# A vision-transformer block in one kernel: half 0 of the batch projected by column tiles straight into the layout of its scores, and row- and column-tiled attention

**Profile.** One profiled execution on the slowest core, in us unless ns is written; L12 is line 12 of the kernel. 1 busy time (PEld: TensorE's weight loads), 2 busy tenths in 40 slices (PEclk: granted clock), 3 DMA queues, 4 the chain that ended last, 5 costly groups with the idle time before them and its releaser, 6 DMA issues.

```text
span 89.0 us, 1461 instructions
## 1 busy us (share of the span) xinstructions
PE 78.4 (88%) x516; PEld 60.9 (68%) x516; DVE 52.1 (59%) x144; ACT 44.2 (50%) x89; POOL 17.5 (20%) x22
## 2 busy tenths in 40 slices
PE   4999698979979799979899979699999999699970
PEld 3778367548748489856886958377676888378850
DVE  4947662338786728537814248972365888694710
ACT  0854769768647673574346464739644272400000
POOL 7811492002349910000000000000523000000000
PEclk9999999999999999999999999999999999999999
DMA  1999900160270000001100002000000000010001
GB/s 21 327 388 419 401 7 0 44 135 1 61 118 7 0 0 4 7 4 30 30 0 0 7 0 45 15 0 0 0 0 0 7 0 0 0 60 0 0 0 60
DMA packets 4330, 4.89 MB, mean 55 GB/s; under 512 B 1634, under 2 KB 3426, under 8 KB 4196
## 3 DMA queue, kind: packets, MB, share of 16 engines
q1 hardware_dynamic: 3892, 4.19, 15.4%
q10 hardware_dynamic: 432, 0.62, 2.3%
HBM read 3.48 MB, written 0.27 MB: 42 GB/s over the span
## 4 chain that ended last, share of the span: by engine, by line
PE 53%; DVE 17%; ACT 10%; DMA 8%; SPq 4%; issue 4%; ACTq 0%; DVEq 0%
PE PS L1153 14%; DMA qkv_c<-qkv_f 8%; PE PS L909 5%; PE PS L1026 5%; SPq L348 4%; PE PS L1107 4%; PE PS L1005 3%; ACT lnv L461 3%; ACT rstd L464 2%; DVE mx L691 2%; DVE prob L696 2%; PE PS L954 2%; PE PS L1141 2%; PE PS L927 2%; PE PS L963 2%
## 5 line engine op out<-in xcount | busy, mean ns | idle before, releaser
L1153 PE MATMUL PS<-hsc,weo_s 128*128 128x260 f32 x56 | 14.0, 382 | 0.0
L832 DVE TENSOR_TENSOR hsc<-hid,PS 128x520 f32<-128x520 f32 x14 | 9.4, 692 | 4.5 <-PE PS L1141 4.5
L1153 PEld LDWEIGHTS PS<-hsc,weo_s 128*128 128x128 f32 x56 | 9.9, 190 | 2.0
L909 PE MATMUL PS<-zeros 128*128 128x256 f32 (+1 forms) x30 | 9.8, 457 | 1.2 <-DVE zeros L601 1.2
L1026 PEld LDWEIGHTS PS<-v,probT 65*65 65x65 f32 x128 | 8.5, 139 | 3.0 <-ACT probT L522 2.6
L1026 PE MATMUL PS<-v,probT 65*65 65x17 f32 x128 | 8.7, 210 | 1.0 <-ACT probT L522 1.0
L691 DVE TENSOR_REDUCE mx<-PS 65x8 f32<-65x520 f32 x8 | 5.6, 696 | 6.4 <-PE PS L1005 6.4
L402 POOL TENSOR_TENSOR hsp<-hid,cb_s 128x520 f32<-128x520 f32 x2 | 2.6, 1284 | 33.5 <-ACT cb_s L565 33.5
L1005 PE MATMUL PS<-k_l,q_l 128*65 128x260 f32 x32 | 8.4, 383 | 0.0
L909 PEld LDWEIGHTS PS<-zeros 128*128 128x128 f32 x30 | 6.8, 237 | 2.3 <-DVE zeros L601 1.2
L1107 PE MATMUL PS<-flat,win_s 128*128 128x260 f32 x32 | 7.9, 385 | 0.0
(11 more groups left out here) (147 smaller groups left out, 136.8 us busy)
## 6 DMA issues: line engine op xcount, KB each, us to landing
weo_s<-weo SPq DMA_DIRECT2D x1, 1024.0 KB, 7.3
qkv_c<-qkv_f SPq DMA_DIRECT2D x8, 97.5 KB, 3.5
wtok_s<-wtok SPq DMA_DIRECT2D x2, 256.0 KB, 3.7
win_s<-win SPq DMA_DIRECT2D x1, 512.0 KB, 5.4
ctx_f<-ctx_c SPq DMA_DIRECT2D x8, 32.5 KB, 2.1
out<-o_s SPq DMA_DIRECT2D x2, 130.0 KB, 1.8
x_s<-patches ACTq DMA_DIRECT2D x1, 256.0 KB, 3.1
x_s<-patches SPq DMA_DIRECT2D x1, 256.0 KB, 4.7
```

The lines of the kernel that those rows point to most:

```text
L832: nc.vector.tensor_tensor(hsc[:, n % 3], hid[:, h, NK:PAIRS], bank(cb_bank(e), HT).unsqueeze(1).to_broadcast([EMB, NK, HT]), ALU.mult).the ...
L909: mm(bank(b, n), zeros[:, 0:EMB], zeros[:, 0:n], start=True, stop=True)
L1153: last = mm(bank(y_bank(h), HT), weo_s[:, e, k], src[:, k], start=False, stop=(e == EXPERTS - 1 and k == NK - 1))
```

**Starting point.**

- median of 3 runs: 91.34 us (90.81 to 97.69)
- the profiled execution's own time: 90.78 us
- its span: 89.0 us
- PE busy: 78.4 us (88%), 516 matmul records
- PEld / DVE / ACT / POOL busy: 60.9 / 52.1 / 44.2 / 17.5 us
- chain that ended last: PE 53%, DVE 17%, ACT 10%, DMA 8%, issue of DMA by SP 4%
- DMA qkv_c<-qkv_f on that chain: 8%
- zero matmuls (L909): 30 records, 9.8 us
- loading an activation table: 1.28 us each, 8 of them
- granted TensorE clock: 1.00 in the whole span

**Task.**

```python
Q = x @ Wq.T + bq
K = x @ Wk.T + bk
V = x @ Wv.T + bv
Q = Q.reshape(B * H, L, dh)      # K and V too; B=8, H=8, L=65, dh=16
attn = jax.nn.softmax(jnp.einsum('bqd,bkd->bqk', Q, K) * scale, axis=-1)
context = jnp.einsum('bqk,bkd->bqd', attn, V)
context = context.reshape(B, L, D)
out = context @ Wo.T + bo + x    # and a layer norm
```

**Patch.** Half 0 of q, k and v is now computed by 16 matmuls per half of the eight chunks (`project_tiles`): for chunk j and image i, weights of 128x32 (16 columns of the chunk and 16 of zeros, `wtile`) and 65 columns of image i write partitions 32i to 32i+31. The result has the layout that the first regroup transfer made, and VectorE (q, k, with the bias) or ScalarE (v) moves it into `q_l`, `k_l`, `v_l`. Half 1 is still projected in full width and regrouped by DMA; its q, k and v copies are all on GpSimd, one behind the other.

A unit is now two images by four groups. Its scores are eight 65x65 matmuls that are 32 deep (one image's rows of `q_l` and `k_l`), so the block-diagonal keys are gone. The product with v is turned round: v is the stationary operand, and the context comes out with channels on partitions; eight more matmuls with a 65x32 matrix of ones give the sums in the same layout. ScalarE takes their inverse as exp(-ln(x)), and VectorE scales straight into `ctx_c`: the transposes and copies of the context are gone. The gate of half 1's token net moves ahead of half 0's norm on ScalarE, and with it the two extra table loads there. All calls of `keep_warm` there and among the units are gone; those at the start and ahead of the router stay. The order among the units is written out by hand, and half 0's output projection comes behind the transposes of unit 4.

```diff
+        def context_rows(pair, i=0, n=UI):
+            return slice(64 * pair + 32 * i, 64 * pair + 32 * i + 32 * n)
+        def context(pair, i=0, n=UI):
+            return PS[context_rows(pair, i, n), CTX_BANK, 0:HT]
+        def denominator(pair, i=0, n=UI):
+            return PS[context_rows(1 - pair, i, n), CTX_BANK, 0:HT]
...
+            sp.wait_ge(s_qkv, 3)
+            sp.wait_ge(s_zero, 1)
+            for i in range(HI):
+                sp.dma_start(qkv_c[32 * i:32 * i + DH].rearrange("d j c t -> d j (c t)"),
+                             qkv_f[:, i].rearrange("p c t -> p (c t)")).then_inc(s_qkvc[i], 16)
...
+                    sp.wait_ge(s_ctxn, h * UNITS + UNITS - 1 + i // UI)
                     sp.dma_start(ctx_f[:, h, i, :], ctx_c[32 * i:32 * i + DH, h]).then_inc(s_ctxf[h], 16)
...
+            pool.wait_ge(s_wqkvo, 16)
+            pool.wait_ge(s_wtile, 1)
+            nc.gpsimd.tensor_copy(wtile[:, :, :, 0:DH],
+                                  wqkvo_s[:, 0:3].rearrange("p c (d j) -> p c j d", j=CHUNKS)).then_inc(s_wtile, 1)
...
+            regrouped(pool)
+            nc.gpsimd.tensor_copy(*chunk_rows(q_l, 0)).then_inc(s_lq1, 1)
+            nc.gpsimd.tensor_copy(*chunk_rows(k_l, 1)).then_inc(s_lk1, 1)
+            nc.gpsimd.tensor_copy(*chunk_rows(v_l, 2)).then_inc(s_lv, 1)
...
             token_gate(0)
-            nc.scalar.preload_act_table_set("natural_log_exp_and_others")
+            token_gate(1)
...
             token_square(0)
+            nc.scalar.preload_act_table_set("natural_log_exp_and_others")
             norm_rstd(0, 0, var_bank(0))
-            nc.scalar.preload_act_table_set("mish")
-            qk_out(0)
-            token_gate(1)
-            nc.scalar.preload_act_table_set("natural_log_exp_and_others")
             token_square(1)
             norm_rstd(0, 1, var_bank(1))
...
+            def unit_denominators(n):
+                pair = unit_place(n)[2] // UI
+                rows = context_rows(pair)
+                act.wait_ge(s_pv, n + 1)
+                nc.scalar.activation(lden[rows], denominator(pair), ACT.Ln).then_inc(s_lden, 1)
+                act.wait_ge(s_lden, n + 1)
+                if n >= 2:
+                    act.wait_ge(s_ctxn, n - 1)
+                nc.scalar.activation(rden[rows], lden[rows], ACT.Exp, scale=-1.0).then_inc(s_rden, 1)
...
+            value_tiles(1)
+            qk_out(0)
             unit_exp(0)
-            for n in range(ALL_UNITS):
-                if n == 7:
-                    norm_rstd(1, 0, ln_var_bank(1, 0))
-                act.wait_ge(s_pT, n + 1)
-                if n >= 2:
-                    act.wait_ge(s_pv, n - 1)
-                nc.scalar.copy(probT[:, n % 2].rearrange("p (g i) k -> p g i k", g=UG), probTs).then_inc(s_pTs, 1)
-                if n == 0:
-                    unit_exp(1)
-                    regrouped(act, 1)
-                    nc.scalar.copy(q_l[:, 1].rearrange("p t j -> p j t"), qkv_c[:, 1, :, 0]).then_inc(s_lq1, 1)
-                if n == 2:
-                    values(1, 1)
-                if n == 3:
-                    context_out(0, 0)
-                if n == 4:
-                    context_out(0, 1)
-                if n == 6:
-                    attended_square(0)
-                if n + 2 < ALL_UNITS:
-                    unit_exp(n + 2)
-                if n == 1:
-                    values(1, 0)
+            qk_out(1)
+            unit_copy(0)
+            unit_exp(1)
+            unit_denominators(0)
+            unit_copy(1)
+            unit_exp(2)
+            unit_denominators(1)
+            unit_copy(2)
+            unit_exp(3)
+            unit_denominators(2)
+            unit_copy(3)
+            unit_denominators(3)
+            values(0)
+            unit_exp(4)
+            values(1)
+            unit_copy(4)
+            unit_exp(5)
+            attended_square(0)
+            unit_denominators(4)
+            norm_rstd(1, 0, ln_var_bank(1, 0))
+            unit_copy(5)
+            unit_exp(6)
             hidden_square(0)
+            unit_denominators(5)
             norm_rstd(2, 0, ln_var_bank(2, 0), 1.0 + EPS)
-            context_out(1, 0)
-            context_out(1, 1)
+            unit_copy(6)
+            unit_exp(7)
+            unit_denominators(6)
+            unit_copy(7)
+            unit_denominators(7)
...
+            def tile_rows(c, tokens):
+                t, done = ((q_l, s_lq), (k_l, s_lk))[c]
+                n = tokens.stop - tokens.start
+                dve.wait_ge(s_tile_mm[c], 1)
+                nc.vector.tensor_tensor(
+                    t[:, 0, tokens].rearrange("p t (b j) -> p b j t", b=2), tiles(c, 0, 2)[:, :, :, tokens],
+                    cols_s[:, C_TILE + CHUNKS * c:C_TILE + CHUNKS * (c + 1)].rearrange("p (b j) -> p b j", b=2)
+                    .unsqueeze(3).to_broadcast([EMB, 2, HI, n]), ALU.add).then_inc(done, 1)
...
             residual_tokens(0)
+            gate_product(1)
             norm_rows(0)
-            value_out(0)
-            gate_product(1)
             residual_tokens(1)
+            tile_rows(0, slice(0, SPLIT))
+            tile_rows(0, slice(SPLIT, TOKENS))
             norm_rows(1)
-            dve.wait_ge(s_zk, 1)
-            keys_of(dve, 0, 1, nc.vector.tensor_copy, s_lkd)
-            keys_of(dve, 0, 2, nc.vector.tensor_copy, s_lkd)
-            queries(0, slice(0, SPLIT))
-            value_out(1)
-            queries(0, slice(SPLIT, TOKENS))
+            tile_rows(1, slice(0, SPLIT))
+            tile_rows(1, slice(SPLIT, TOKENS))
...
                 dve.wait_ge(s_rden, n + 1)
-                nc.vector.tensor_tensor(
-                    ctxn[:, h, UG * u:UG * u + UG, :, 0:DH],
-                    pv[:, :, 0:DH].rearrange("p (g i) d -> p g i d", g=UG),
-                    rden[:, n % 2].rearrange("p (g i) -> p g i", g=UG).unsqueeze(3)
-                    .to_broadcast([TOKENS, UG, HI, DH]), ALU.mult).then_inc(s_ctxn, 1)
+                if part == 0:
+                    edge, edge_j, whole, tokens = slice(t_mid * CHUNKS, HT), slice(0, j_mid), slice(0, t_mid * CHUNKS), slice(0, t_mid)
+                else:
+                    edge, edge_j, whole, tokens = (slice(0, CHUNKS - j_mid), slice(j_mid, CHUNKS), slice(CHUNKS - j_mid, HT),
+                                                   slice(t_mid + 1, TOKENS))
+                nc.vector.tensor_tensor(ctx_c[rows, h, edge_j, t_mid], context(pair)[:, edge], rden[rows, edge],
+                                        ALU.mult)
+                nc.vector.tensor_tensor(ctx_c[rows, h, :, tokens].rearrange("p j t -> p t j"),
+                                        context(pair)[:, whole].rearrange("p (t j) -> p t j", j=CHUNKS),
+                                        rden[rows, whole].rearrange("p (t j) -> p t j", j=CHUNKS),
+                                        ALU.mult).then_inc(s_ctxn, 1)
...
             softmax_shift(0)
+            values(0)
             softmax_shift(1)
-            for n in range(ALL_UNITS):
-                if n + 2 < ALL_UNITS:
-                    softmax_shift(n + 2)
-                if n == 7:
-                    attended_rows(0)
-                    hidden_rows(0)
-                context_norm(n)
+            values(1)
+            softmax_shift(2)
+            context_norm(0)
+            value_out()
+            softmax_shift(3)
+            context_norm(1)
+            context_norm(2)
+            context_norm(3)
+            softmax_shift(4)
+            softmax_shift(5)
+            context_norm(4)
+            attended_rows(0)
+            hidden_rows(0)
+            softmax_shift(6)
+            context_norm(5)
+            softmax_shift(7)
+            context_norm(6)
             flat_rows(0)
+            context_norm(7)
             router_logits(0)
...
+            def project(c):
+                pe.wait_ge(s_n1, 2)
+                if c == 2:
+                    pe.wait_ge(s_qkv, 2)
+                mm(bank(qkv_bank(c), HT), wqkvo_s[:, c], n1[:, 1], start=True, stop=True).then_inc(s_qkv_mm, 1)
+            def project_tiles(c, half):
+                pe.wait_ge(s_n1, 1)
+                pe.wait_ge(s_wtile, 2)
+                if c == 2:
+                    pe.wait_ge(s_XB, 2)
+                for j in range(HI):
+                    for i in range(HI):
+                        last = mm(tiles(c, half)[32 * i:32 * i + 32, 0, j], wtile[:, c, half * HI + j],
+                                  n1[:, 0, i * TOKENS:(i + 1) * TOKENS], start=True, stop=True)
+                if c == 2 or half == 1:
+                    last.then_inc(s_tile_mm[c], 1)
             centered_weights()
             center_positions(0)
             token_net(0, 0)
             token_net(0, 1)
+            token_net(1, 0)
             embed(0)
             tokens_out(0)
+            token_net(1, 1)
             token_var(0)
-            token_net(1, 0)
             center_positions(1)
-            pe.wait_ge(s_wqkvo, 16)
```

(193 more changed lines are left out.)

175 lines of the change are left out of this document (64 added, 111 removed).

**After the run.** Slower: a run takes 7.9% more time than it did.

The changed kernel takes 98.7 us (median of 4 runs, 97.63 to 99.78), the kernel before 91.2 us: 1.0785 times as long, 95% interval 1.0676 to 1.0894. It is slower. The profiled execution of the changed kernel was the 99.78 us one, with a span of 97.6 us. In it half 0's normed rows were begun at 15.90 us; in four later kernels with the same instructions up to there they were begun at 14.36 to 15.19 us, so times early in this profile are 0.7 to 1.5 us late. The ratios leave out executions that the chip disturbed, so a median can lie above what its ratio gives.

The account below looks back on a forecast made before the run. The chain up to half 0's router logits (52.5 us) was taken to bound the kernel, the 36.5 us behind it untouched. Logits at 51.0 us, less what the last scaling takes back, gave about 0.9 us less: 90.4 us, range 86.5 to 94.5.

Parts of the forecast that it names:

- the sum: Whole kernel: the gains and delays up to half 0's router logits add to about 0.9 us less, 90.4 us.
- The danger I named: Half 0's projection: tiles don't overlap and records cost 60 ns or more; projection and contexts add 4 to 5 us, 95 us.
- I had estimated 34: Half 0's projection: 32 columns take half of a 64 ns weight load, tiles overlap, 32 records cost 1.1 us.
- The start: Up to unit 0's first scores: they begin at about 20.3 us instead of 22.5, 2.2 us won.
- the 14.5 of the forecast: Half 0's normed rows: ready at 13.6 us before, put at 14.5 behind a second gate's matmuls and one table load.
- Half 1's delay: Half 1's late v projection and regrouping: copies end at 35.3 us, so unit 4's scores come 3.0 us later than 32.3.
- The units' length: Units 4 to 7: two more ScalarE activations each (0.9 us), 3.9 us per unit, 15.6 from 35.3 to the logits.
- A second term: Last unit's scaling: behind a logarithm and an exponential, it takes back some of the 1.5 us.
- the 1.5 us that the logits gain: Half 0's router logits: start at 51.0 us instead of 52.5, their chain now running under units 4 to 7.

**Why the prediction was wrong.**

I had predicted 90.4 us within 86.5 to 94.5; the kernel takes 98.7.

**The main cause: TensorE lost its clock.** In the changed kernel the granted clock is 0.50, 1.2 GHz, from 31.0 to 51.3 us and again from 55 to 65 us; before the change it was 1.00 from end to end. Nothing but matmuls of zeros in TensorE's idle places, 14 calls of them, took the time from 1.0785 to 1.0214 times that of the kernel before; 20 calls, with which the mean clock was 1.00 in the six runs compared, took it to 1.0081 (about 1.010 with two more runs at that clock). So (7.85 - 0.81) / 7.85, nine tenths of the loss, goes with the clock.

The step that failed is that every term of the sum was a duration read at full clock and used at full clock: what a lower clock would cost stood in it at nothing, without a reason. The forecast had 15.6 us from unit 4's scores to half 0's logits. They took 21.3 us (36.50 to 57.81), and 17.2 with 14 calls of zeros (35.26 to 52.44). The change had taken work from TensorE (wide block-diagonal scores, context transposes, matmuls of zeros) and had put two activations and a second scaling into each unit's chain; I summed their time and didn't ask what TensorE does meanwhile. It waited, at first 1.3 us for unit 1's scaling, and came back at half speed.

Which part of the change lets the clock fall stays open. It isn't the missing matmuls of zeros alone: the old kernel without them kept 1.00 through all of attention and took 1.0071 times as long. Nor is it that one wait: with GpSimd's weight copy held back, the changed order came out of the same wait of 1.30 us at 1.00, lost the clock at the next one, near 31.8 us, and still took 97.95 us. What is shown is that the new order loses it in attention in each of the three kernels profiled that have no matmuls of zeros among the units.

The Trainium skill, in "TensorE: Matmul & The Clock Gate" (Part 1, What's actually happening), says that the throttled state is the default and activity releases it. The trace agrees: 0.50 from 31.0 us on behind an idle place, and 1.00 over that stretch with zeros in the idle places, in otherwise the same program. The same page of the Trainium skill (A second HAM failure mode: psum-queue depth-cycling) describes a kernel whose short waits between groups of matmuls made the clock swing; here too it went 1.00, 0.50, 0.96, 0.50, 1.00.

**The danger I named was the wrong one.** As the way to 95 us I gave tiles that don't overlap, at 60 ns or more a record. They overlap: 64 records of 128x32 weights and 65 columns started and ended within 1.11 us, 17 ns each, against 64 ns for one weight load of 65 columns before the change. I had estimated 34. "TensorEngine Tiling (Array Packing)" of the Trainium skill (Theoretical Speedup) gives up to 4 times for a dimension of at most 32; 64 over 17 is 3.7, which doesn't test it, since the one is a weight load and the other a matmul. The time came out slower than this scenario all the same, by another way.

**The start came out at its forecast by luck: two errors met.** The first scores were forecast at 20.3 us and measured at 20.3 in the profile, and at 19.0 in the kernel with 14 calls of zeros, whose program is the same up to there: quicker tiles, against normed rows that came at 15.1 to 16.3 us instead of the 14.5 of the forecast. While GpSimd made the copy into padded weights, VectorE's two additions took 1.90 us instead of 0.49; but with the copy held back the kernel still took 97.95 us, and the rows came only 0.3 us earlier.

**Half 1's delay was right, and isn't the loss.** Half 1's late regrouping was to put off unit 4's scores by 3.0 us. They were forecast at 35.3 us; they began at 36.5, and at 35.26 with the zeros. But issuing the regroup transfers 3.5 us earlier left the kernel at 97.89 us with the clock falling as before, and with the clock held by matmuls of zeros it gave 92.1 and 93.3 us in two runs, no gain over the 91.6 to 92.9 without it.

**The units' length was mis-sized even where the clock stood.** I had 3.9 us for each, 15.6 to the logits; in the kernel with 14 calls of zeros, at a clock of 1.00 over this stretch, they took 17.2. These are the maxima of units 4 to 7 in that kernel's timeline on VectorE:

```profile
35.98 0.70 DVE L709 TENSOR_REDUCE mx<-PS 65x8 f32<-65x520 f32 x1 [1.15 <-PE PS L1057]
...
37.33 0.69 DVE L709 TENSOR_REDUCE mx<-PS 65x8 f32<-65x520 f32 x1
...
41.35 0.16 DVE L730 TENSOR_TENSOR ctx_c<-PS,rden 64x4 f32<-64x4 f32 x1 [2.61 <-ACT rden L512]
...
43.16 0.69 DVE L709 TENSOR_REDUCE mx<-PS 65x8 f32<-65x520 f32 x1
...
47.85 0.70 DVE L709 TENSOR_REDUCE mx<-PS 65x8 f32<-65x520 f32 x1 [0.69 <-PE PS L1057]
```

Unit 6's maximum stands in VectorE's queue behind unit 4's scaling, which waits 2.6 us for the inverse sums, and behind half 0's two residual operations: 5.8 us from the start of unit 5's maximum to that of unit 6's, and 4.7 to unit 7's. Units 6 and 7 went one behind the other rather than overlapped. The zeros stand in TensorE's queue too, so a part of this can be theirs; that wasn't separated. A second term was too small: the last scaling was to take some of the 1.5 us that the logits gain, 0.6 by the sum. The shared net's first matmul, which waits for that scaling, began 1.75 us behind the logits (52.44 to 54.19), before the change 0.47 (timeline of the kernel before):

```profile
52.99 2.88 PE L1107 MATMUL PS<-flat,win_s 128*128 128x260 f32 x12
...
57.28 0.29 PE L1126 MATMUL PS<-identb,route 65*128 65x65 bf16 x4 [0.55 <-DVE route L814]
```

Even so half 0's norms under the units pay: from unit 4's scores to the shared net it is 18.9 us against 20.7 before the change (32.28 to 52.99), 1.8 us less. Against it stand unit 4's later start, 3.0 us (35.26 for 32.28), and the stretch from the shared net's first matmul to the router's transposes, 5.25 us for 4.29, part of it at the lower clock; 3.0 - 1.8 + 1.0 is the 2.2 us by which this run's span is over the old one (91.2 and 89.0). With the clock held throughout, by 20 calls, the kernel takes about 1% more than the old one, where the sum had 1% less: without the clock the forecast would have stood within its range, on the wrong side of the old time.

**What to carry to other kernels.**

When a change takes matmuls away or narrows them and puts ScalarE and VectorE steps between them, ask at each new wait of TensorE what its clock will do, and give the forecast a second sum for the case that it falls; durations read at full clock hold only while the clock does. First look at the granted clock by stretches, then fill the idle places with matmuls of zeros as a test: they add work, so where the kernel gets faster with them, the clock was the loss. Rearranging the transfers didn't show it here. Moving work that isn't what TensorE's idle place waits for bought nothing here: issued 3.5 us earlier, the regroup left the time within 1% of where it was.

**What the runs showed that I had not expected.**

- Idle length alone doesn't tell whether the clock falls. The old order without its matmuls of zeros had TensorE idle for 1.5 us at 19.1 us, and 3.89 us busy out of 6, and kept 1.00; the changed kernel lost it behind 1.3 us at 29.5, after a stretch of narrow, tiled matmuls, and with GpSimd's copy held back the same order passed that wait at 1.00. The kernel with 14 calls of zeros kept it over 44 to 46 us with TensorE busy for 0.50 us. Nor does the clock always fall at the wait: in that kernel it fell at 55.2 us, 1 us after TensorE had come back from 1.1 idle us at 54.19. Whether narrow tiles weigh less than wide matmuls wasn't tried on its own.
- Once lost, the clock stayed at 0.50 for 20 us although TensorE was busy for 17.4 of 20.3 us.
- Column tiles of 32 with float32 at 65 columns went at 17 ns a record over 64 records. The scores of one unit, row-tiled, 32 deep and two images in turn, took 0.90 us for 16 records in unit 0 and 0.69 in units 1 to 3, where the wide block-diagonal form took 1.06 and 1.04 us for 4.
